# Splitting the hidden-state products of a gated recurrent update into three float32r products

## The diff under test

The state and `w_hh` are each split into a high and a low float32r part, and each of the six products with `w_hh` (three gates, two halves) becomes three. ScalarE makes the high parts: that of the weights after head 4, that of the state after `conv_hi_part(1)`. VectorE makes the weights' low part in the attention stage, and GpSimd the state's low part. The gate h waits for both. `h0_t`, `w_val` and two slots of `ring` are reused for the new buffers and `x_conv`'s parts.

```diff
+                nc.sbuf_tensor("h0_t", [P, N], F32) as h0_t, nc.sbuf_tensor("w_val", [P, H, D], F32) as w_val:
...
+        h1_hi = sb("h1_hi", [P, N], F32R)
+        h1_lo = sb("h1_lo", [P, N], F32R)
+        sb("ring_rest", [P, RING - T - 2, N])
...
+        x_conv_hi = sb("x_conv_hi", [P, N], F32R)
+        x_conv_lo = sb("x_conv_lo", [P, N], F32R)
+        w_hh_hi = sb("w_hh_hi", [P, 3 * D], F32R)
+        w_hh_lo = sb("w_hh_lo", [P, 3 * D], F32R)
...
             rstd(1, 1)
+            pool.wait_ge(conv_lo_ready, 2)
+            pool.wait_ge(h1_hi_ready, 1)
+            pool.tensor_tensor(h1_lo[:, :], h1_t, h1_hi[:, :].bitcast(F32), ALU.subtract).then_inc(h1_split, 1)
...
             def hidden(g):
-                return [(w_hh[:, g * D:(g + 1) * D], h1_t)]
+                w_hi, w_lo = w_hh_hi[:, g * D:(g + 1) * D], w_hh_lo[:, g * D:(g + 1) * D]
+                return [(w_hi, h1_hi), (w_hi, h1_lo), (w_lo, h1_hi)]
...
             pe.wait_ge(kern_ready, T)
+            pe.wait_ge(w_hh_split, 1)
+            pe.wait_ge(h1_split, 1)
             gate(halves(gate_h_ps), hidden(2), [], gate_h_product)
...
+                elif h == 4:
+                    act.wait_ge(late_loaded, 16)
+                    copy(w_hh_hi[:, :], w_hh).then_inc(w_hh_hi_ready, 1)
...
             conv_hi_part(1)
+            act.wait_ge(msg_split, 1)
+            copy(h1_hi[:, :], h1_t).then_inc(h1_hi_ready, 1)
             act.wait_ge(nmp_product, 1)
...
+                elif j == 4:
+                    dve.wait_ge(w_hh_hi_ready, 1)
+                    dve.tensor_tensor(w_hh_lo[:, :], w_hh, w_hh_hi[:, :].bitcast(F32), ALU.subtract).then_inc(w_hh_split, 1)
```

## The program it belongs to

```python
# h: normalised and rectified state, 1024 x 128; x_conv, x_nmp: 1024 x 128 each
x_in = concatenate([x_conv, x_nmp], axis=-1)
gi = x_in @ w_ih.T + b_ih          # w_ih: 384 x 256
gh = h @ w_hh.T + b_hh             # w_hh: 384 x 128
r = sigmoid(gi_r + gh_r)
z = sigmoid(gi_z + gh_z)
n = tanh(gi_n + r * gh_n)
x = x + (1 - z) * n + z * h
```

## The kernel as it stood

| quantity | before |
|---|---|
| time, median of 3 runs | 224.01 us |
| span of the profiled execution (slowest core, core 7) | 222.3 us |
| spans of the 8 cores | 219.8 to 222.3 us |
| PE busy | 212.2 us, 95% |
| DVE busy | 160.4 us, 72% |
| ACT busy | 69.8 us, 31% |
| POOL busy | 7.0 us, 3%, 15 instructions |
| chain that ended last | PE 92%, DMA 4%, ACT 2%, DVE 1% |

### Its profile

One profiled execution on the slowest core, in us unless ns is written; L12 is line 12 of the kernel. 1 busy time (PEld: TensorE's weight loads), 2 busy tenths in 40 slices (PEclk: granted clock), 3 DMA queues, 4 the chain that ended last, 5 costly groups with the idle time before them and its releaser, 6 DMA issues.

```text
span 222.3 us, 3680 instructions; the slowest of 8 cores (219.8 to 222.3 us)
## 1 busy us (share of the span) xinstructions
PE 212.2 (95%) x1523; PEld 196.4 (88%) x1523; DVE 160.4 (72%) x294; ACT 69.8 (31%) x141; POOL 7.0 (3%) x15
## 2 busy tenths in 40 slices
PE   8399999999999999999999999999999999999990
PEld 8398999999999999999999999999887878886760
DVE  0721797999989999999474485766562479995464
ACT  2021654034041040040040040000395978843331
POOL 0400000000010000000000000002030000000000
PEclk9855699999999999999999999999999999999998
DMA  5999005911200202020000000000000000000002
GB/s 120 322 321 327 12 6 133 362 60 77 93 4 0 94 3 94 3 94 0 3 1 0 3 0 3 0 0 3 0 3 0 0 0 0 3 0 0 0 1 94
DMA packets 2976, 12.45 MB, mean 56 GB/s; under 512 B 336, under 2 KB 400, under 8 KB 2320
## 3 DMA queue, kind: packets, MB, share of 16 engines
q1 hardware_dynamic: 2592, 11.40, 15.2%
q10 hardware_dynamic: 368, 0.82, 1.4%
HBM read 11.67 MB, written 0.56 MB: 55 GB/s over the span
## 4 chain that ended last, share of the span: by engine, by line
PE 92%; DMA 4%; ACT 2%; DVE 1%; issue 0%; ACTq 0%; DVEq 0%
PE banks L419 51%; PE banks L468 10%; PE banks L363 6%; PE banks L522 6%; PE banks L504 5%; DMA ring<-in_fc_t 4%; PE banks L371 2%; PE banks L492 2%; PE banks L328 2%; PE banks L438 2%; PE banks L353 1%; PE banks L338 1%; ACT values L596 1%; PE banks L345 1%; PE banks L396 1%; PE banks L443 1%
## 5 line engine op out<-in xcount | busy, mean ns | idle before, releaser
L419 PE MATMUL banks<-values,ring 128*128 128x129 f32 x1024 | 116.1, 275 | 0.0
L419 PEld LDWEIGHTS banks<-values,ring 128*128 128x128 f32 x1024 | 115.1, 192 | 0.2 <-issue 0.2
L795 DVE SCALAR_TENSOR_TENSOR ring<-r_row,p_col,adj_t 128x1024 f32<-128x1024 f32 (+2 forms) x80 | 81.5, 1066 | 16.6 <-PE banks L419 15.6
L555 ACT ACTIVATE values<-v_col 128x8 f32<-128x8 f32 x8 | 1.7, 218 | 81.3 <-PE banks L363 81.3
L814 DVE SCALAR_TENSOR_TENSOR y<-banks,rden,y 128x128 f32<-128x128 f32 x64 | 17.5, 344 | 0.4
L596 ACT ACTIVATE values<-banks,v_col 128x128 f32<-128x128 f32 x64 | 17.3, 380 | 0.0
L363 PE MATMUL banks<-w_val,h_t 128*128 128x128 f32 x128 | 15.6, 275 | 0.0
L363 PEld LDWEIGHTS banks<-w_val,h_t 128*128 128x128 f32 x128 | 14.9, 192 | 0.0
L468 PE MATMUL banks<-conv_hi 128*128 128x512 f32 x34 | 13.8, 405 | 0.0
L468 PE MATMUL banks<-conv_hi,conv_lo 128*128 128x512 f32 x34 | 13.4, 394 | 0.0
L468 PE MATMUL banks<-conv_lo,conv_hi 128*128 128x512 f32 x30 | 11.8, 395 | 0.0
(11 more groups left out here) (145 smaller groups left out, 207.3 us busy)
## 6 DMA issues: line engine op xcount, KB each, us to landing
adj_t<-in_adj_t SPq DMA_DIRECT2D x4, 1024.0 KB, 15.5
r_row<-r_rows SPq DMA_DIRECT2D x7, 512.0 KB, 3.6
layer<-in_raw SPq DMA_DIRECT2D x1, 1472.0 KB, 11.4
ring<-in_fc_t ACTq DMA_DIRECT2D x1, 512.0 KB, 8.5
ring<-in_fp SPq DMA_DIRECT2D x1, 512.0 KB, 9.2
out_t<-ring SPq DMA_DIRECT2D x2, 256.0 KB, 2.0
late<-in_late SPq DMA_DIRECT2D x1, 368.0 KB, 11.7
vecs<-in_vecs SPq DMA_DIRECT2D x1, 336.0 KB, 7.9
```

The costliest lines, as they stand in the source:

```text
L419: last = pe.matmul(o_block(j, i), block(scores, first + i), values[h % 2][:, t, :], start=(t == 0 and i % 3 == 0), stop=(t == T - 1), skip ...
L555: return act.activation(dst, src, ACT.Copy)
L795: dve.scalar_tensor_tensor(out=ring[:, tile_slot(j, t), cols], in0=r_row[h % R_ROWS][:, cols], scalar=p_col[:, t, h:h + 1], in1=adj_t[:, t ...
```

## On the chip

The kernel needs nearly the same time, 0.39% more.

The changed kernel took 224.73 us against 224.01 us before (medians of 20 runs each). The ratio is 1.0039 with a 95% interval of 1.0025 to 1.0053, so the kernel became 0.56 to 1.19 us longer, about 0.9. The ratio leaves out four of the 40 executions, three before and one after, that took 250 to 257 us in a slower state which both kernels show.

What follows compares the result with a forecast made beforehand. TensorE's gate products were taken to set the end: about 1.0 us saved by cheaper products, against a wait of GpSimd's subtraction (2.4 us) less 0.9, gave half a microsecond longer, 224.6 us, between 223.4 and 226.0.

Steps and rivals of the forecast that it cites:

- The stretch sets the end: Gates after the message steps: TensorE's products lie on the chain from 203.44 us for 12.81 us; changes there move the end equally.
- The products: Six products with w_hh in the gates: plain 0.86 us, three split-operand steps 0.70; 0.16 saved each, about 1.0 us together.
- The wait: Before the first gate product: GpSimd's subtraction starts about 202.4, 0.9 us before TensorE is ready; its length less 0.9 is added.
- The listed price of the subtraction: GpSimd's state low part: half the skill's 4,497 ns for 2,048 elements, 2.25 us, would make the net change +0.4 us.
- The weights' split and the reused buffers: Attention stage: two weight-split operations of 384 columns, where ScalarE and VectorE are ahead of TensorE, were counted as nothing.
- The sum: Whole kernel: net change is GpSimd's subtraction less 1.9 us; at 2.4 us, half a microsecond longer, 224.6 us.

## Looking back

### Why the prediction was right

The main cause: TensorE's first product with `w_hh` waits 1.63 us for GpSimd's subtraction that makes the state's low part, which starts too late, while the eighteen split products in place of six plain ones give back only 1.05 us. With ScalarE's copy of the high part moved ahead by one operation, and nothing else changed, the wait was gone and the kernel took 223.31 us against 224.51 us for the kernel before in the same comparison, 0.57% below it instead of 0.39% above.

Point by point:

- **The stretch sets the end.** The prediction took TensorE's gate products as the path, so that any delay or saving there moves the end by as much. That held: both kernels without the wait (the high part copied earlier; plain products with no wait) keep messages and gates in one unbroken chain, and in four of the five changed kernels the time follows, within its interval, the length of the stretch from the last message step to the last gate product. The exception is the kernel with plain float32 products and the wait kept, whose stretch grew by 1.67 us and whose time by 1.05 (0.72 to 1.39); by the traces what is missing lies in the first 33 us, the only part ahead of the stretch that differed between kernels and cores.
- **The products.** A plain float32 product was taken as 0.86 us and three split-operand steps as 0.70, so about 1.0 us for six. Measured: the gates take 13.67 us before and 12.62 after, 1.05 less. Without the wait, plain products took 13.63 us and split ones 12.54, 1.09 less, and the times of that pair differ by about 0.47% (ratios 0.9990 and 0.9943). Three times as many products are thus a saving here, but a small one.
- **The wait.** The prediction put GpSimd's start 0.9 us before TensorE comes to the gates, and guessed the subtraction at 2.4 us, halfway between VectorE's rate and three times that. It took 2.36 us. That the middle of so wide a range fell so close was partly luck: no row had a price for GpSimd, and only the listed price below spoke for it. The start was right too. It came at 202.91, and the last message step on that core lay 0.52 us later than in the trace of before (203.56 against 203.04), so it is 202.39 on the time line of before; 202.4 was forecast. Here two small omissions cancelled: the copy started 0.09 us before the end of the operation ahead of it, and GpSimd started 0.14 us after the copy's end. The delay came out at 1.63 us instead of 1.5; the 0.14 us between the subtraction's end and the first product had been left out.
- **The listed price of the subtraction.** The Trainium skill, GPSIMD Engine Reference, section 3.1, lists 4,497 ns for 2,048 elements. Half of it, an estimate, is 2.25 us; the trace's 2.36 us is close, and longer by 0.11.
- **Where the subtraction runs matters less than when it starts.** With it on VectorE, in the same place, the delay fell to 0.46 us and the kernel took 223.77 us (224.51 before). On GpSimd but started about 2.6 us earlier against TensorE's messages, it cost nothing.
- **The weights' split and the reused buffers** were counted as nothing. With all of that in place, but with plain products and no wait, the kernel took 224.24 us, a ratio of 0.9990 (0.9976 to 1.0004) to the kernel before. The two splits of the weights, 0.57 us on ScalarE at 82.95 and 0.55 us on VectorE at 115.31 in the changed kernel, lie in the 170.2 us between early attention and the last message step, a length that is the same within 0.12 us on every core of all six kernels.
- **The sum.** About half a microsecond longer was forecast, 224.6 us; the stretch grew by 0.58 us and the time by 0.39%, to 224.73 us. What exceeds 0.58 in the time is within its interval (0.56 to 1.19 us).

What stays open is why the kernel with plain products and the wait grew by less than its stretch: its first 33 us, which the edit doesn't touch, seem to have been about half a microsecond shorter than before.

### What to carry to other kernels

When products get cheaper by preparing their operands, date the whole preparation against the moment at which TensorE first needs it: here copy and subtraction took 3.4 us together, and starting the copy ahead of one other copy turned a 0.39% loss into a 0.57% gain. A slow engine is fine for such work if it can start early enough; look first for a gap of the engine that feeds it, as ScalarE's idle 1.95 us ahead of its last rectified copy. Gains below a microsecond are better read from a stretch that lies alike on every core than from spans, which scatter by more than that.

### What the runs showed of the hardware that was not expected

GpSimd and VectorE slowed each other unequally. In the kernel with the early high part, GpSimd's subtraction (until 202.75) overlapped VectorE's operation at L911 (from 201.84), which reads two operands from SBUF: that took 1.46 us, where it takes 0.69 with GpSimd idle, and GpSimd's went from 2.36 to 2.44 us. The same operation in the changed kernel:

```profile
201.85 0.69 DVE L911 SCALAR_TENSOR_TENSOR x_conv_lo<-ring,x_conv_hi 128x512 fp32r<-128x512 f32 x1 [0.70 <-ACT x_conv_hi L691]
```

GpSimd had started first, and VectorE's operation ended 0.55 us after GpSimd's. At its usual rate it did most of its 0.69 us of work in those 0.55, so beside GpSimd it got through only some 0.14 of it in 0.91 us (an estimate from these figures). VectorE's operation at L906, which reads one tile from PSUM and one from SBUF, lay wholly beside the same subtraction and took 0.74 us, as it does without it in the changed kernel. All eight cores show 1.45 or 1.46 us at L911. The Trainium skill, GPSIMD Engine Reference, section 1, says that GpSimd shares its SBUF interfaces with VectorE and that VectorE's instructions with two SBUF inputs contend; the trace agrees, and adds that here the loss fell almost wholly on VectorE.
